# Two edge stages of a graph network: steps of one 512-edge window become steps of two 256-edge windows, each with a tile of its own

### Which function is being tuned?

```python
edge_index = jnp.stack([src, dst])
...
# third layer: gathers by col = dst, sums by row = src
xj = node_features[col]
s, v = xj[:, :64], xj[:, 64:].reshape(e, 32, 3)
m0 = s @ Wm_ss * dist * INV8 + jnp.einsum('eui,ei->eu', v, r_vec) @ Wm_vv * (...)
m1 = (s @ Wm_sv)[:, :, None] * r_vec[:, None, :] * INV8 + jnp.einsum('eui,uw->ewi', v, Wm_vs) * dist[:, :, None] * ...
...
agg = jax.ops.segment_sum(msg, row, num_segments=n)
...
# fourth layer: gathers by src, sums by dst
ss, vv = s[src], v[src]
dot = jnp.einsum('eui,ei->eu', vv, e1)
p3 = (ss @ W3)[:, :, None] * e1[:, None, :] * INV3
p5 = jnp.einsum('eui,uw->ewi', jnp.cross(vv, e1[:, None, :]), W5) * INV6
...
m_agg = jax.ops.segment_sum(m, dst, num_segments=n)
```

### What was edited?

`e2` and `e3` take the 256-edge plan (`GF`). A step still holds 512 records, now as two pieces of 256 edges (`W2` = 2) that each have their own first edge, tile, record transfer, PSUM tile and accumulate. The number of steps goes from `STEPS_GE` = (100000 + 25 x 511) // 512 = 220 to `NS` = 208, and the buffers of records and rows from 10 to 8. The preparation makes one plan more (`src`, 256), which is only stored to DRAM; `e2` and `e3` each load their three tables (416 entries, one of them broadcast to 128 partitions) at the stage's head. `e1` and `collect_stage` are called without `fine` and keep their steps.

```diff
+SLF = 8
+def load_schedule(sp, sched, row, loaded):
+
+    n = sched[2].shape[1]
+    sp.dma_start(sched[0][:, :], row[0][:, 0:n]).then_inc(loaded, 16)
+    sp.dma_start(sched[1][:, :], row[1][:, 0:n]).then_inc(loaded, 16)
+    sp.dma_start(sched[2][:, :], row[2][:, 0:n].broadcast_to([P, n])).then_inc(loaded, 16)
...
-def edge_loop(net, tag, kind, rec, sched, table, acc, C, key=0):
+def edge_loop(net, tag, kind, rec, sched, table, acc, C, key=0, fine=False):
...
+    reload = sched if fine else None
+    SL, NI, W2 = (SLF, NS, WB) if fine else (SLOTS, STEPS_GE, 1)
+    NJ, JW, GW = NI // SL, JB // W2, GE // W2
...
-        agg_ps = [net.ps(f"{tag}_agg_ps{s}", [P, 512], c) for s in range(2)]
+        agg_ps = [[net.ps(f"{tag}_agg_ps{s}{w}", [P, 512], c) for w in range(W2)] for s in range(2)]
...
         def _(sp):
+            if reload:
+                load_schedule(sp, sched, [d.rearrange("(o n) -> o n", o=1) for d in net.steps_in_dram[reload]],
+                              sched_here)
+                sp.wait_ge(sched_here, 48)
+
             def load(j, u):
                 i = SL * j + u
                 if has(j, u, -SL):
                     sp.wait_ge(agg_done, i - SL + 1)
-                e = sp.value_load(erow[0:1, bass.ds(i, 1)], min_val=0, max_val=E)
-                sp.dma_start(recs[:, u, :, :], rec[bass.ds(e, GE), 0:W].rearrange("(p j) w -> p j w", j=JB))\
-                    .then_inc(rec_loaded[u], 16)
+                for w in range(W2):
+                    e = sp.value_load(erow[0:1, bass.ds(W2 * i + w, 1)], min_val=0, max_val=TOTAL - GW)
+                    sp.dma_start(recs[:, u, w * JW:(w + 1) * JW, :],
+                                 rec[bass.ds(e, GW), 0:W].rearrange("(p j) w -> p j w", j=JW))\
+                        .then_inc(rec_loaded[u], 16)
...
-            def add_up(j, u):
+            def add_up(j, u, w=0):
 
                 i = SL * j + u
-                t = dve.value_load(trow[0:1, bass.ds(i, 1)], min_val=0, max_val=NT)
-                dve.wait_ge(agg_done, i + 1)
-                if has(j, u, -1):
-                    dve.wait_ge(acc_added, i)
+                t = dve.value_load(trow[0:1, bass.ds(W2 * i + w, 1)], min_val=0, max_val=NT)
+                if w == 0:
+                    dve.wait_ge(agg_done, i + 1)
+                if w or has(j, u, -1):
+                    dve.wait_ge(acc_added, W2 * i + w)
                 to = acc[:, bass.ds(t, 1), :].rearrange("p a b -> p (a b)")[:, 0:C]
-                dve.tensor_tensor(to, to, agg_ps[u % 2][:, 0:C], ALU.add).then_inc(acc_added, 1)
+                dve.tensor_tensor(to, to, agg_ps[u % 2][w][:, 0:C], ALU.add).then_inc(acc_added, 1)
...
+                if W2 > 1 and has(j, u, -1):
+                    add_up(j + (u - 1) // SL, (u - 1) % SL)
                 if has(j, u, 1):
                     relate(j + (u + 1) // SL, (u + 1) % SL)
                 if has(j, u, -1):
-                    add_up(j + (u - 1) // SL, (u - 1) % SL)
+                    add_up(j + (u - 1) // SL, (u - 1) % SL, W2 - 1)
...
                     for q in range(JB):
-                        last = pe.matmul(agg_ps[m][:, 0:C], hot[:, m, q, :], msg[:, m, q, 0:C], start=(q == 0),
-                                         stop=(q == JB - 1))
+                        last = pe.matmul(agg_ps[m][q // JW][:, 0:C], hot[:, m, q, :], msg[:, m, q, 0:C], start=(q % JW == 0),
+                                         stop=(q % JW == JW - 1))
...
-            prepare_edges(net, ins, rec_dst, [("src", GE, by_src), ("dst", GE, by_dst), ("dst", GF, by_dst_fine)],
+            prepare_edges(net, ins, rec_dst, [("src", GE, by_src), ("src", GF, None), ("dst", GE, by_dst), ("dst", GF, by_dst_fine)],
...
-        edge_loop(net, "e2", "plain", made, by_src, table, acc, CM, key=1)
+        edge_loop(net, "e2", "plain", made, ("src", GF), table, acc, CM, key=1, fine=True)
...
-        edge_loop(net, "e3", "cross", rec_dst, by_dst, table, acc, 4 * VD)
+        edge_loop(net, "e3", "cross", rec_dst, ("dst", GF), table, acc, 4 * VD,
+                  fine=True)
```

More of the change, by code:

```diff
@@ L22 @@
 GE = JB * P
[L24 to L27, removed]
+STEPS_GE = (E + NT * (GE - 1)) // GE
+SLOTS = 10
+assert STEPS_GE % SLOTS == 0 and EP * EC == E
 GF = 2 * P
@@ L32 @@
 STEPS = {GE: 2, GF: -(-NW // P)}
+SLF = 8
+assert NS % SLF == 0 and SLF % 2 == 0
 ER = (NW - E // GF) * GF // P
@@ L218, in prepare_edges @@
                 plans.setdefault(t, []).append((G, H, s, sched))
+                net.steps_in_dram[t, G] = s["dram"]
             counts_ps = {t: net.ps(f"{t}_counts_ps", [P, 512], c) for t in keys}
@@ L270, in schedule @@
                         row = [d.rearrange("(o n) -> o n", o=1) for d in s["dram"]]
-                        sp.dma_start(sched[0][:, :], row[0]).then_inc(sched_loaded, 16)
-                        sp.dma_start(sched[1][:, :], row[1]).then_inc(sched_loaded, 16)
-                        sp.dma_start(sched[2][:, :], row[2].broadcast_to([P, H * P])).then_inc(sched_loaded, 16)
+                        if sched is not None:
+                            load_schedule(sp, sched, row, sched_loaded)
                 for t in keys:
@@ L297, in _ @@
                 schedule("dst")
-                sp.wait_ge(sched_loaded, 48 * len(scheds))
+                sp.wait_ge(sched_loaded, 48 * sum(sched is not None for _, _, sched in scheds))
                 for s in range(2):
@@ L422, in places, with windows @@
                     for G, H, plan, _ in plans[t]:
-                        windows(s, G, H, {k: v[:, :] for k, v in plan.items() if k != "dram"})
-                def windows(s, G, H, w):
+                        windows(t, s, G, H, {k: v[:, :] for k, v in plan.items() if k != "dram"})
+                def windows(t, s, G, H, w):
                     steps_i = w["steps_i"].rearrange("p (a n) -> p a n", a=2)
@@ L446, in windows @@
                     step(dve.scalar_tensor_tensor(w["step_e"], step_no[:, 0:H], float(G), w["sums"], ALU.mult, ALU.add))
-                    if G == GF:
+                    if G == GF and t == "dst":
                         step(dve.tensor_scalar(w["sums"], w["step_t"], float(NT), float(GF), ALU.is_ge, ALU.mult))
@@ L769, in _, with collect_stage @@
                 pool.wait_ge(stored[s], 64 * len(range(s, NS, SO)))
-def collect_stage(net, tag, rec, sched, acc, C, layers, fills):
+def collect_stage(net, tag, rec, sched, acc, C, layers, fills, fine=False):
     nc = net.nc
-    erow, trow, tbase = sched
+    reload = sched if fine else None
+    SL, NI, W2 = (SLF, NS, WB) if fine else (SLOTS, STEPS_GE, 1)
+    NJ, JW, GW = NI // SL, JB // W2, GE // W2
     with net.stage() as c:
+        if reload:
+            sched = (net.sb(f"{tag}_erow", [1, NW], I32, c), net.sb(f"{tag}_trow", [1, NW], I32, c),
+                     net.sb(f"{tag}_tbase", [P, NW], F32, c))
+            sched_here = net.sem(f"{tag}_sched_here", c)
+        erow, trow, tbase = sched
         recs = net.sb(f"{tag}_recs", [P, SL, JB, BW], F32, c)
@@ L814, in load @@
                     sp.wait_ge(agg_done, i - SL + 1)
-                e = sp.value_load(erow[0:1, bass.ds(i, 1)], min_val=0, max_val=E)
-                sp.dma_start(recs[:, u, :, :], rec[bass.ds(e, GE), 0:BW].rearrange("(p j) w -> p j w", j=JB))\
-                    .then_inc(rec_loaded[u], 16)
+                for w in range(W2):
+                    e = sp.value_load(erow[0:1, bass.ds(W2 * i + w, 1)], min_val=0, max_val=TOTAL - GW)
+                    sp.dma_start(recs[:, u, w * JW:(w + 1) * JW, :],
+                                 rec[bass.ds(e, GW), 0:BW].rearrange("(p j) w -> p j w", j=JW))\
+                        .then_inc(rec_loaded[u], 16)
             steps(sp, load)
@@ L860, in _ @@
             dve.wait_ge(acc_zero, 1)
-            def add_up(j, u):
+            if reload:
+                dve.wait_ge(sched_here, 48)
+            def add_up(j, u, w=0):
                 i = SL * j + u
-                t = dve.value_load(trow[0:1, bass.ds(i, 1)], min_val=0, max_val=NT)
-                dve.wait_ge(agg_done, i + 1)
-                if has(j, u, -1):
-                    dve.wait_ge(acc_added, i)
+                t = dve.value_load(trow[0:1, bass.ds(W2 * i + w, 1)], min_val=0, max_val=NT)
[3 more added lines that the diff above has]
+                    dve.wait_ge(acc_added, W2 * i + w)
                 to = acc[:, bass.ds(t, 1), :].rearrange("p a b -> p (a b)")[:, 0:C]
-                dve.tensor_tensor(to, to, agg_ps[u % 2][:, 0:C], ALU.add).then_inc(acc_added, 1)
+                dve.tensor_tensor(to, to, agg_ps[u % 2][w][:, 0:C], ALU.add).then_inc(acc_added, 1)
             def relate(j, u):
                 i = SL * j + u
-                dve.wait_ge(rec_loaded[u], 16 * j + 16)
-                dve.tensor_scalar(rel[:, u % 2, :], recs[:, u, :, 1], tbase[:, bass.ds(i, 1)], None, ALU.subtract)\
-                    .then_inc(rel_ready, 1)
+                dve.wait_ge(rec_loaded[u], 16 * W2 * j + 16 * W2)
```

(61 more changed lines are left out.)

### What did one profiled run look like?

One profiled execution on the slowest core, in us unless ns is written; L12 is line 12 of the kernel. 1 busy time (PEld: TensorE's weight loads), 2 busy tenths in 40 slices (PEclk: granted clock), 3 DMA queues, 4 the chain that ended last, 5 costly groups with the idle time before them and its releaser, 6 DMA issues. The chain is left out here.

```text
span 6865.6 us, 107950 instructions
## 1 busy us (share of the span) xinstructions
PE 5189.3 (76%) x23276; PEld 3131.3 (46%) x23277; DVE 4797.9 (70%) x10938; ACT 2237.5 (33%) x7578; POOL 3531.7 (51%) x3482
## 2 busy tenths in 40 slices
PE   5177777769899888888877777777699956666666
PEld 4033333359555455555555555555455533333335
DVE  9677777757677789999954555555467777777773
ACT  2132222200011133333323222222111156666663
POOL 0077777720000077777733777777200067777771
PEclk9998888889899899999976989889799988888886
DMA  2344454479333233333352333333633323333344
GB/s 59 95 143 135 136 138 136 134 231 298 127 111 106 77 84 87 87 87 87 87 56 58 77 76 77 77 76 76 83 110 110 109 70 80 81 80 80 81 76 60
DMA packets 680303, 693.36 MB, mean 101 GB/s; under 512 B 343397, under 2 KB 589907, under 8 KB 680047
## 3 DMA queue, kind: packets, MB, share of 16 engines
q0 software_dynamic: 166656, 344.94, 20.2%
q1 hardware_dynamic: 427094, 286.00, 14.6%
q10 hardware_dynamic: 86438, 61.09, 3.8%
HBM read 555.46 MB, written 113.95 MB: 98 GB/s over the span
## 5 line engine op out<-in xcount | busy, mean ns | idle before, releaser
L1000 POOL DMA_INDIRECT e_rows<-table,e_far x2640 | 2685.9, 1017 | 2635.1 <-ACT e_far L1011 1865.3
L1239 PE MATMUL e_agg_ps<-e_msg,e_hot 128*128 128x385 f32 (+1 forms) x3520 | 1424.2, 554 | 535.9 <-ACT e_msg L1048 362.3
L1239 PEld LDWEIGHTS e_agg_ps<-e_msg,e_hot 128*128 128x128 f32 x3520 | 719.1, 215 | 1146.3 <-issue 865.3
L765 POOL DMA_INDIRECT made<-sp_made,sp_place x832 | 844.2, 1015 | 567.0 <-DVE sp_made L736 322.0
L625 PE MATMUL sp_row_ps<-tab,sp_hotT 128*128 x1664 | 776.5, 621 | 340.7 <-DVE sp_hotT L708 340.4
L1233 PE MATMUL e_agg_ps<-e_msg,e_hot 128*128 128x288 f32 x1760 | 674.4, 469 | 179.8 <-DVE e_msg L1126 179.7
L625 PEld LDWEIGHTS sp_row_ps<-tab,sp_hotT 128*128 128x128 f32 x1664 | 348.9, 218 | 767.7 <-issue 767.7
L1043 ACT ACTIVATE e_msg<-e_rows,e_recs 128x160 f32<-128x160 f32 x880 | 304.7, 416 | 862.3 <-DMA e_rows<-table,e_far 862.3
L1228 PE MATMUL e_agg_ps<-e_rows,e_hot 128*128 128x160 f32 x1760 | 442.9, 337 | 144.2 <-DMA e_rows<-table,e_far 127.7
L1045 ACT ACTIVATE e_scaled<-e_rows,e_recs 128x160 f32<-128x160 f32 x880 | 304.6, 416 | 689.4 <-DMA e_rows<-table,e_far 689.4
L1228 PEld LDWEIGHTS e_agg_ps<-e_rows,e_hot 128*128 128x128 f32 x1760 | 369.3, 217 | 316.6 <-issue 181.1
(11 more groups left out here) (346 smaller groups left out, 8275.2 us busy)
## 6 DMA issues: line engine op xcount, KB each, us to landing
e_recs<-made SPq DMA_DIRECT2D x220, 400.0 KB
n_xrep<-n_flat SPq DMA_DIRECT2D x520, 128.0 KB
sp_keyb<-dst_row ACTq DMA_DIRECT2D x416, 128.0 KB
e_rows<-table,e_far POOLq DMA_INDIRECT x2640
n_arep<-n_flat SPq DMA_DIRECT2D x260, 128.0 KB
e_recs<-rec_dst SPq DMA_DIRECT2D x440, 46.0 KB
made<-sp_made,sp_place POOLq DMA_INDIRECT x832
sp_recs<-rec_dst SPq DMA_DIRECT2D x416, 23.0 KB
```

What stands on the lines that cost most here:

```text
L765: pool.indirect_dma_start(made, bass.IndirectOffsetOnAxis(ap=place[:, u, q:q + 1], axis=0), to[:, u % SO, q, :], None).then_inc(stored[u % ...
L1000: pool.indirect_dma_start(rows[:, u, q, :], None, table[0:NT * P, :], bass.IndirectOffsetOnAxis(ap=far[:, u, q:q + 1], axis=0))\
L1239: last = pe.matmul(agg_ps[m][:, 0:C], hot[:, m, q, :], msg[:, m, q, 0:C], start=(q == 0), stop=(q == JB - 1))
```

### How fast was the old version?

| | |
|---|---|
| median of 3 runs | 6866.24 us (6855.89 to 6880.7) |
| profiled execution | 6867.42 us, span 6865.6 us |
| mean granted TensorE clock | 0.895 |
| busy: PE / VectorE / ScalarE / GpSimd | 76% / 70% / 33% / 51% |
| row gathers of the three edge loops (L1000) | 2640, busy 2685.9 us |

### What did the forecast say?

GpSimd's back-to-back gathers were taken to bound both stages: 129 us saved by fewer steps minus 13 us added gave 116 us less. With a few us taken off for longer gathers, 6758 us was forecast, range 6728 to 6812.

### What happened to the run time?

The kernel now needs 2.9% less time.

The kernel after takes 6668.85 us (median of 4 runs, 6667.05 to 6670.41), beside 6863.57 us for the kernel before: a ratio of 0.9713, 95% interval 0.9694 to 0.9732. The profiled execution took 6670.41 us, its span is 6668.6 us.

The account below looks back on a forecast made before the run.

Parts of the forecast that it names:

- GpSimd's gathers set the pace of both stages, and a step costs four of them: Second and third stage: GpSimd issues gathers back to back, four a step, 5.30 and 5.48 us a step.
- Twelve steps fall away in each stage, at the mean of 5.30 and 5.48 us: 129 us: Second and third stage: 208 steps instead of 220, 129 us less, all on the path.
- A gather keeps its length, or gets longer beside more VectorE work: GpSimd's gathers in both stages: a few us taken off the gain for gathers lengthened by additional VectorE work.
- the 0.4 us a step more that was named as the risk: Both stages: longer gathers or third-stage engine waits add 166 us, giving about 6910 us; chance of slower 0.04.
- The second accumulate fits into VectorE's idle time: VectorE, second and third stage: 0.62 and 0.55 us more a step fit into waits of 2.4 and 1.2 us.
- Reloads, 8 us, and an additional plan, 5 us: Table reloads at stage heads, 4 us each; some 22 small VectorE instructions in the preparation, about 5 us.

### Why was the prediction wrong?

The kernel became 195 us faster, 6668.85 us against 6863.57, where 108 us and a range from 6728 us on were forecast. The main cause of the gain is the one that was forecast: each of the two stages has twelve steps fewer. In the traces that is 143 of the 221.5 us by which the two edge loops, from first gather to last accumulate, became shorter. The other 78 us are what the prediction had wrong: it let the gathers keep their length or get longer, and they got shorter, because the additional accumulate moved VectorE's one-hot comparison, which delays a gather that begins beside it. With that accumulate put behind the comparison, and all else as in the kernel after, the kernel took 6727.31 us, 115 us less than the kernel before in the same group of runs (6842.79 us). Without the shorter gathers the gain is close to the 108 us forecast.

The traces add up. Six of the twelve steps in each stage held edges: at the 5.295 and 5.484 us that such a step took before, they are 64.7 us. Six were empty: from the first empty step to the last accumulate it was 98.1 and 100.0 us before and 59.5 and 59.9 us after, 78.7 us less. The 201 steps with edges that stay went from 5.295 to 5.066 us and from 5.484 to 5.324 us, 78.2 us. Outside the loops the table reloads cost 5.2 + 4.7 us. Of the 14 us ahead of the second stage 3.5 us are the additional plan (the first operation behind it in the preparation moved from 164.76 to 168.25 us); the rest isn't resolved, as kernels that are alike up to the first row gather lay at 2373 to 2397 us there. Together 64.7 + 78.7 + 78.2 - 9.9 - 14.0 - 0.6 = 197 us, the difference of the spans.

The runs give the same loops in another order. Before they took 1194.2 + 1235.2 = 2429.4 us. With the last 12 windows, all empty, left out and 8 buffers it was 2248.5 (-180.9). With pieces of 256, and the comparison in its old place, 2281.5 (+33.0). With the comparison moved, the kernel after, 2207.9 (-73.6).

- *GpSimd's gathers set the pace of both stages, and a step costs four of them.* Right: its gaps in the trace after are issue time (153.6 of 168.8 us in a stretch of the second stage, 149.4 of 183.2 in one of the third).
- *Twelve steps fall away in each stage, at the mean of 5.30 and 5.48 us: 129 us.* Right in the number of steps, but this term was mis-sized: it measured 143 us. Only 207 of the 220 windows held edges, and 201 of the 208 pairs of pieces, so half of the steps that went were empty, and those cost 6.6 us each, counted up to the last accumulate. Their gathers fetch node 0's row 128 times, these rows land late, and GpSimd waits for a ScalarE that waits for them. Up to the last gather the last 12 steps took 75.5 and 78.0 us. With all steps kept, but padding that names 128 different nodes, they took 63.7 and 65.1 us and the kernel 6803.75 instead of 6851.45 us. With the last 12 windows left out and 8 buffers, the kernel before took 6671.99 instead of 6842.79 us, 171 us less, where twelve mean steps are 129; with 10 left out and 10 buffers kept, 6725.26 instead of 6851.45 us, 126 us less, where ten mean steps are 108.
- *A gather keeps its length, or gets longer beside more VectorE work.* This step failed, and in its sign; it is most of what the forecast missed. In the second stage the mean went from 1021 to 960 ns, in the third from 1066 to 1028. A gather that begins while VectorE runs an operation with two SBUF inputs is held until about that operation's end: before, the comparison was running 0.13 us after the start of 76 of 302 gathers, and these had a mean of 1.248 us beside 0.945 for the others, and they sat on the path. The second accumulate reads PSUM, delays no gather, and moved the comparison 0.9 us later, to where gathers begin ahead of it or near its end. With the comparison in its place but its ramp read from PSUM, the kernel before took 6717.24 instead of 6842.79 us and the second stage's gathers 945 ns. A useless copy from PSUM ahead of each accumulate took it to 6774.07 us. The Trainium skill, page "SBUF — State Buffer", section "Who interferes with whom", states that "A DVE instruction with two SBUF inputs contends with a GpSimd instruction that reads SBUF"; by that rule the gather, which reads its row numbers from SBUF, and the comparison meet, and the trace agrees: 945 ns with one SBUF input, 1021 with two. The doubled record transfers did little to the gathers: with the comparison in its old place they took 1034 and 1058 ns, and the 0.4 us a step more that was named as the risk did not show. TensorE's mean granted clock, 0.895 before and 0.906 after, isn't the reason either: GpSimd's waits for TensorE were 4.9 us in 800 us of the second stage before, and 15.2 us in 700 us after.
- *The second accumulate fits into VectorE's idle time.* Right: VectorE still waits 0.2 us a step for rows in the third stage. (Its wait before was divided by 162 steps; the rows have 164, and it stays 1.2 us.) But pieces weren't free: with the comparison in its old place the two loops were 33.0 us longer than with 512-edge windows and as many steps. About 19 us of that is a step of 5.341 instead of 5.288 us and 5.453 instead of 5.410; most of the rest came behind the start of the last gather (19.9 and 19.3 us instead of 13.0 and 14.8), as 7 of the 208 pairs are still empty where 1 of the 208 windows was.
- *Reloads, 8 us, and an additional plan, 5 us.* About right: 9.9 us and 3.5 us. In the second stage the tables' first issue stood 4.8 us ahead of the first record's (3710.79 to 3715.57 us).

What stays open: with 12 windows left out and 8 buffers a step of the third stage was 5.410 us, where that of the kernel before was 5.485, with other runs of 10 buffers at 5.433 and 5.470. So a part of 15 us of the 180.9 may be the buffers, or scatter of where gathers and VectorE's operations meet.

### What carries over to other kernels?

When GpSimd's indirect DMAs set the pace, look in the timeline at which VectorE operation is running as each of them begins. Here one operation with two SBUF inputs at that place cost the gather up to the operation's remaining time, and reading one input from PSUM, or putting a PSUM operation ahead of it, took the wait away. When a change cuts steps, look at what those that go hold, and don't price them at the mean: a static bound's last steps may be empty. Here leaving out the last 12 windows, which are empty for these inputs, gave 171 us, more than the smaller pieces did with the comparison in its old place (115 us). Padding indices should name different rows.

### What did the runs show of the hardware?

- A gather is held only at its beginning. In the kernel before an operation with two SBUF inputs that began 0.12 us after a gather had (4299.66 and 4299.54 us) left it at 0.95 us and took its usual 0.56 us itself. One that was running when the gather began held it to about its own end: 0.46 us were left of the comparison at 4302.04 us, and the gather was 0.34 us longer. From 4000 to 4400 us this holds for all 62 gathers that began 0.04 us or more into the comparison: each was longer by what was left of the comparison less 0.13 us. The 14 that began nearer to its start weren't longer, and the 41 of the kernel after that began in its last 0.13 us weren't either. The Trainium skill, page "SBUF — State Buffer", section "SBUF: two separate sides", says that whichever of the two starts first has the shared ports for its whole instruction and the other blocks fully; for these gathers the trace differs, since VectorE's operation ran at its usual length inside a gather of 0.95 us, and the measurement decides.
- Accumulates, which read one input from PSUM, held no gather: in the third stage of the kernel before, from 5800 to 6200 us, the 14 gathers 0.13 us into which an accumulate was running had a mean of 0.945 us, the 50 with the comparison running there 1.195 us.
- A gather of one row 128 times lands later than one of 128 rows. In the second stage VectorE began to use a step's rows 1.7 us behind the step's last gather (the median of the first 200 steps), and up to 14.1 us behind it in the 13 empty steps at the end; with nothing else changed but the padding's node numbers these had at most 1.8 us. The last seven full lengths of a step were 6.6 to 7.6 us against 5.2 to 5.5 us.
